# Last layer of a four-layer graph network: two dense layers as three one-pass products each, their steps placed behind chunks 1 to 4

## The diff under test

In the first four of the five rounds the first and second dense layer are computed like the aggregation: the weights are split once into `w_hi` and `w_lo`, the aggregated block into `agg_hi` (ScalarE) and `agg_lo` (VectorE), the first hidden layer into `hidden_hi` and `hidden_lo`, and each product is three fp32r matmuls. The third dense layer, and the whole last round, stay as they are. The steps of ScalarE move from behind chunks 1, 3, 5, 7 to behind 1, 2, 3, 4, and those of VectorE from behind 3, 5, 7 to behind 1, 2, 3, 4, 7; TensorE's stay behind 0, 2, 4. A wait of ScalarE for the block before (`temps_free`) is dropped. The two buffers of each split lie over the pairs `agg_pair` and `t45`.

```diff
-ACT_STAGES, DVE_STAGES = {1: 0, 3: 1, 5: 2, 7: 3}, {3: 0, 5: 1, 7: 2}
+ACT_STAGES = {1: 0, 2: 1, 3: 2, 4: 3}
+DVE_STAGES = {1: 0, 2: 1, 3: 2, 4: 3, 7: 4}
+LAST_STAGES = {1: 0, 3: 1, 5: 3, 7: 4}
...
+                def three(o, i, hi, lo):
+
+                    w_of = w_hi[:, 2 * (r % 2) + i, :]
+                    mm(o, w_of, hi, stop=False)
+                    mm(o, w_of, lo, start=False, stop=False)
+                    mm(o, w_lo[:, 2 * (r % 2) + i, :], hi, start=False).then_inc(mm_done, 1)
+
                 def first(b):
-                    pe.wait_ge(agg_copied, b + (MLP0 * BLOCKS + n + 1))
-                    mm(e[0][:, :], weight(k), aggT[:, :]).then_inc(mm_done, 1)
...
+                    pe.wait_ge(w_split, 2)
+                    pe.wait_ge(dve_part, 2 * b + (BLOCKS + 2 * n + 1))
+                    three(e[0][:, :], 0, agg_hi[:, :], agg_lo[:, :])
 
                 def second(b):
-                    pe.wait_ge(dve_part, 2 * b + (BLOCKS + 2 * n + 1))
-                    mm(e[1][:, :], weight(k + 1), t[0][:, :]).then_inc(mm_done, 1)
...
+                    pe.wait_ge(dve_part, 2 * b + (BLOCKS + 2 * n + 2))
+                    three(e[1][:, :], 1, hidden_hi[:, :], hidden_lo[:, :])
 
                 def third(b):
-                    pe.wait_ge(dve_part, 2 * b + (BLOCKS + 2 * n + 2))
+                    pe.wait_ge(second_made, b + (n + 1))
...
# ScalarE, mlp(r, b, stage)
                 if stage == 0:
                     aggregated(p, b)
-                    nc.scalar.activation(aggT[:, :], acc[:, b % 2, :],
+                    copied = aggT if r == ROUNDS - 1 else agg_hi
+                    nc.scalar.activation(copied[:, :], acc[:, b % 2, :],
                                          ACT.Copy).then_inc(agg_copied, 1)
-                    temps_free(p, b)
...
+                elif stage == 2:
+                    if r == ROUNDS - 1:
+                        return
+                    act.wait_ge(hidden_made, b + (r * BLOCKS + 1))
+                    nc.scalar.activation(hidden_hi[:, :], t[0][:, :],
+                                         ACT.Copy).then_inc(hidden_rounded, 1)
...
+            for i, k in enumerate((W_UV, W_VU)):
+                nc.scalar.activation(w_hi[:, 2 * i:2 * i + 2, :], w[:, k:k + 2, :],
+                                     ACT.Copy).then_inc(w_rounded, 1)
...
# VectorE, mlp(r, b, stage)
+                if stage == 0:
+                    if r == ROUNDS - 1:
+                        return
+                    dve.wait_ge(agg_copied, b + (p * BLOCKS + 1))
+                    tt(agg_lo[:, :], acc[:, b % 2, :], agg_hi[:, :].bitcast(FP32),
+                       ALU.subtract).then_inc(dve_part, 1)
+                    return
+                if stage in (1, 3):
+                    k = stage // 2
+                    dve.wait_ge(hidden_lin, 2 * b + (2 * r * BLOCKS + k + 1))
...
+                if stage == 2:
+                    if r == ROUNDS - 1:
+                        return
+                    dve.wait_ge(hidden_rounded, b + (r * BLOCKS + 1))
+                    tt(hidden_lo[:, :], t[0][:, :], hidden_hi[:, :].bitcast(FP32),
+                       ALU.subtract).then_inc(dve_part, 1)
                     return
...
+            for i, k in enumerate((W_UV, W_VU)):
+                dve.wait_ge(w_rounded, i + 1)
+                tt(w_lo[:, 2 * i:2 * i + 2, :], w[:, k:k + 2, :], w_hi[:, 2 * i:2 * i + 2, :].bitcast(FP32),
+                   ALU.subtract).then_inc(w_split, 1)
```

More of the change, by code:

```diff
@@ L208, in build @@
         result = x_gru
-        w = sb("w", W_ALL, P)
+        w, w_at = sb_at("w", W_ALL, P)
+        w_hi = over("w_hi", w_at, 4, P)
+        w_lo = over("w_lo", w_at + 4 * P * 4, 4, P)
         cols = sb("cols", C_ALL)
@@ L226, in build @@
         t = [pair[:, i, :] for pair in (t01, t23, t45) for i in range(2)]
+        agg_hi, agg_lo = over("agg_hi", agg_at, BW), over("agg_lo", agg_at + 4 * BW, BW)
+        hidden_hi, hidden_lo = over("hidden_hi", t45_at, BW), over("hidden_lo", t45_at + 4 * BW, BW)
         adj_hi += [over("adj_hi8", t23_at, HALF_QT, BW), over("adj_hi9", t45_at, HALF_QT, BW)]
@@ L302, in build @@
         hidden_lin = sem("hidden_lin")
+        hidden_made, hidden_rounded = sem("hidden_made"), sem("hidden_rounded")
+        second_made = sem("second_made")
+        w_rounded, w_split = sem("w_rounded"), sem("w_split")
         score_ready = sem("score_ready")
@@ L487, in mlp_slots @@
                 n = r * BLOCKS
-                def first(b):
-                    pe.wait_ge(agg_copied, b + (MLP0 * BLOCKS + n + 1))
-                    mm(e[0][:, :], weight(k), aggT[:, :]).then_inc(mm_done, 1)
-                def second(b):
-                    pe.wait_ge(dve_part, 2 * b + (BLOCKS + 2 * n + 1))
-                    mm(e[1][:, :], weight(k + 1), t[0][:, :]).then_inc(mm_done, 1)
+                def three(o, i, hi, lo):
[3 more added lines that the diff above has]
+                    mm(o, w_lo[:, 2 * (r % 2) + i, :], hi, start=False).then_inc(mm_done, 1)
+                def first(b):
+                    if r == ROUNDS - 1:
+                        pe.wait_ge(agg_copied, b + (MLP0 * BLOCKS + n + 1))
+                        mm(e[0][:, :], weight(k), aggT[:, :]).then_inc(mm_done, 1)
+                        return
+                    pe.wait_ge(w_split, 2)
+                    pe.wait_ge(dve_part, 2 * b + (BLOCKS + 2 * n + 1))
+                    three(e[0][:, :], 0, agg_hi[:, :], agg_lo[:, :])
+                def second(b):
+                    if r == ROUNDS - 1:
+                        pe.wait_ge(hidden_made, b + (n + 1))
+                        mm(e[1][:, :], weight(k + 1), t[0][:, :]).then_inc(mm_done, 1)
+                        return
+                    pe.wait_ge(dve_part, 2 * b + (BLOCKS + 2 * n + 2))
+                    three(e[1][:, :], 1, hidden_hi[:, :], hidden_lo[:, :])
                 def third(b):
-                    pe.wait_ge(dve_part, 2 * b + (BLOCKS + 2 * n + 2))
+                    pe.wait_ge(second_made, b + (n + 1))
                     for q in range(QT):
@@ L696, in aggregated @@
                 act.wait_ge(adj_used, (b + p * BLOCKS) * CHUNKS + CHUNKS)
[L698 to L703, removed]
             def small(n, func):
@@ L910, in mlp @@
                 p = MLP0 + r
+                c = (C_UV, C_VU)[r % 2]
                 if stage == 0:
                     aggregated(p, b)
-                    nc.scalar.activation(aggT[:, :], acc[:, b % 2, :],
+                    copied = aggT if r == ROUNDS - 1 else agg_hi
+                    nc.scalar.activation(copied[:, :], acc[:, b % 2, :],
                                          ACT.Copy).then_inc(agg_copied, 1)
-                    temps_free(p, b)
-                elif stage < 3:
-                    k = stage - 1
+                elif stage in (1, 3):
+                    k = stage // 2
                     act.wait_ge(mm_done, mm_before(p, b) + (k + 1))
-                    c = (C_UV, C_VU)[r % 2] + k
                     nc.scalar.activation(t[2 + k][:, :], e[k][:, :], ACT.Identity,
-                                         bias=cols[:, c:c + 1]).then_inc(hidden_lin, 1)
+                                         bias=cols[:, c + k:c + k + 1]).then_inc(hidden_lin, 1)
+                elif stage == 2:
[4 more added lines that the diff above has]
+                                         ACT.Copy).then_inc(hidden_rounded, 1)
                 elif p == PASSES - 1:
@@ L946, in stages @@
             def stages(r, b):
-                return lambda c: mlp(r, b, ACT_STAGES[c]) if c in ACT_STAGES else None
+                at = LAST_STAGES if r == ROUNDS - 1 else ACT_STAGES
+                return lambda c: mlp(r, b, at[c]) if c in at else None
             act.wait_ge(nodes_loaded, 16)
@@ L1000, in _ @@
                         round_hi(p, b, stages(r, b - 1))
-            for stage in range(4):
+            for stage in range(5):
                 mlp(ROUNDS - 1, BLOCKS - 1, stage)
@@ L1452, in mlp @@
                 p = MLP0 + r
-                if stage < 2:
-                    dve.wait_ge(hidden_lin, 2 * b + (2 * r * BLOCKS + stage + 1))
-                    leaky(t[stage][:, :], t[2 + stage][:, :]).then_inc(dve_part, 1)
+                if stage == 0:
+                    if r == ROUNDS - 1:
+                        return
+                    dve.wait_ge(agg_copied, b + (p * BLOCKS + 1))
+                    tt(agg_lo[:, :], acc[:, b % 2, :], agg_hi[:, :].bitcast(FP32),
+                       ALU.subtract).then_inc(dve_part, 1)
+                    return
+                if stage in (1, 3):
+                    k = stage // 2
+                    dve.wait_ge(hidden_lin, 2 * b + (2 * r * BLOCKS + k + 1))
+                    leaky(t[k][:, :], t[2 + k][:, :])                        .then_inc((hidden_made, second_made)[k], 1)
+                    return
+                if stage == 2:
+                    if r == ROUNDS - 1:
+                        return
```

(8 more changed lines are left out.)

## What the kernel has to compute

```python
def _mlp(x, W1, b1, W2, b2, W3, b3):
    a = jax.nn.leaky_relu
    x = a(x @ W1 + b1, NEG_SLOPE)
    x = a(x @ W2 + b2, NEG_SLOPE)
    return a(x @ W3 + b3, NEG_SLOPE)
u, v = (u_node_feats, v_node_feats)
for _ in range(NUM_ROUNDS):                # 3
    v = _mlp(uv_adj_mat @ u, uv_W1, uv_b1, uv_W2, uv_b2, uv_W3, uv_b3)
    u = _mlp(vu_adj_mat @ v, vu_W1, vu_b1, vu_W2, vu_b2, vu_W3, vu_b3)
return v
```

## The kernel as it stood

| what | value |
|---|---|
| median of three runs | 1927.23 us |
| profiled execution, own time | 1922.29 us |
| its span | 1920.5 us |
| TensorE busy | 1842.1 us (96%) |
| VectorE busy | 1619.5 us (84%) |
| ScalarE busy | 1349.7 us (70%) |
| mean granted TensorE clock | 0.987 |
| chain that ended last | TensorE 70%, VectorE 18%, issue 7% |
| HBM traffic | 284 GB/s over the span |

### Profiler output for the unedited kernel

How to read it: one execution, slowest core, us unless ns; L and a number is a source line. 1 busy time by engine, 2 the same in 40 slices (tenths; PEclk the granted TensorE clock), 3 DMA queues, 4 the chain that set the end, 5 groups by cost and what they waited for, 6 DMA issues and landing times.

```text
span 1920.5 us, 28499 instructions
## 1 busy us (share of the span) xinstructions
PE 1842.1 (96%) x9292; PEld 1454.9 (76%) x9292; DVE 1619.5 (84%) x2614; ACT 1349.7 (70%) x1632; POOL 0.8 (0%) x7
## 2 busy tenths in 40 slices
PE   7999999999959999999999999999999999999997
PEld 3565564667749999999788888888888888888885
DVE  1576675888889999998788888888889988889997
ACT  0564664877779988998677777777777777776774
POOL 0000000000000000000000000000000000000000
PEclk9999999999979999999999999999999999999998
DMA  9766665788825555555899999999999999999992
GB/s 395 290 239 242 218 233 205 288 303 311 299 87 198 189 186 189 182 188 185 291 343 341 341 347 346 341 341 343 341 343 341 341 344 341 342 347 349 353 354 103
DMA packets 75803, 545.40 MB, mean 284 GB/s; under 512 B 8544, under 2 KB 8544, under 8 KB 9824
## 3 DMA queue, kind: packets, MB, share of 16 engines
q1 hardware_dynamic: 75744, 544.58, 77.5%
HBM read 542.45 MB, written 2.10 MB: 284 GB/s over the span
## 4 chain that ended last, share of the span: by engine, by line
PE 70%; DVE 18%; issue 7%; ACT 2%; DMA 1%; DVEq 1%; SPq 0%; ACTq 0%
PE acc L409 59%; PE epi L409 11%; DVE ring L1028 6%; DVE adj_lo L1028 3%; DVE ring L1397 2%; DVE t L1034 1%; DVE work L1031 1%; DMA ring<-in_adj 1%; PE epi L621 1%; DVE sc L1028 1%; DVE stats L1048 0%; DVE x_gru L1031 0%; ACT t L741 0%; DVE t L1028 0%; DVE stats L1175 0%
## 5 line engine op out<-in xcount | busy, mean ns | idle before, releaser
L1028 DVE TENSOR_TENSOR adj_lo<-ring,adj_hi 128x1024 fp32r<-128x1024 f32 x780 | 902.5, 1218 | 137.4 <-ACT adj_hi L936 134.1
L936 ACT ACTIVATE adj_hi<-ring 128x1024 fp32r<-128x1024 f32 x780 | 771.8, 1050 | 106.2 <-PE acc L409 98.4
L409 PE MATMUL acc<-adj_hi,value_hi 128*128 128x512 f32 x1280 | 534.4, 418 | 4.4 <-DVE adj_lo L1028 4.4
L409 PE MATMUL acc<-adj_hi,value_lo 128*128 128x512 f32 x1280 | 501.1, 391 | 0.0
L409 PE MATMUL acc<-adj_lo,value_hi 128*128 128x512 f32 x1280 | 500.0, 391 | 0.0
L409 PEld LDWEIGHTS acc<-adj_hi,value_hi 128*128 128x128 f32 x1280 | 240.8, 188 | 71.3 <-DVE adj_lo L1028 15.5
L409 PEld LDWEIGHTS acc<-adj_lo,value_hi 128*128 128x128 f32 x1280 | 240.9, 188 | 66.4 <-issue 18.7
L409 PEld LDWEIGHTS acc<-adj_hi,value_lo 128*128 128x128 f32 x1280 | 240.6, 188 | 51.3
L871 ACT ACTIVATE ring<-ring,minus_max 128x2048 f32<-128x2048 f32 x64 | 128.3, 2005 | 29.8 <-DVE minus_max L1397 28.8
L1028 DVE TENSOR_TENSOR ring<-ring,xT 128x1536 f32<-128x1536 f32 (+2 forms) x65 | 146.5, 2254 | 2.2 <-ACT work L881 2.0
L409 PE MATMUL acc<-x_gru,pair 128*128 128x128 f32 x1024 | 126.4, 279 | 12.7 <-ACT pair L900 12.5
(11 more groups left out here) (187 smaller groups left out, 1978.5 us busy)
## 6 DMA issues: line engine op xcount, KB each, us to landing
ring<-in_adj SPq DMA_DIRECT2D x448, 1024.0 KB, 4.8
ring<-in_adj_rows SPq DMA_DIRECT2D x64, 1024.0 KB, 5.1
xT<-in_x_feats SPq DMA_DIRECT2D x1, 2048.0 KB, 25.9
out<-x_gru SPq DMA_DIRECT2D x8, 256.0 KB, 5.3
x_in<-in_x_nodes SPq DMA_DIRECT2D x1, 1792.0 KB, 9.0
w<-in_weights SPq DMA_DIRECT2D x1, 1024.0 KB, 13.0
brow<-in_rows SPq DMA_DIRECT2D x1, 320.0 KB, 13.3
x_in<-in_x_nodes SPq DMA_DIRECT2D x1, 256.0 KB, 3.1
```

The costliest lines, as they stand in the source:

```text
L409: return nc.tensor.matmul(o, lhsT, rhs, start=start, stop=stop)
L936: nc.scalar.activation(adj_hi[hi_buffer(p, c, h)][:, :, :], ring[:, c, part, :], ACT.Copy).then_inc(hi_ready, 1)
L1028: return v.tensor_tensor(o, a, b, op)
```

## On the chip

About level: a run takes 0.49% less time than it did.

| | before | after |
|---|---|---|
| median | 1923.32 us (7 runs) | 1914.26 us (7 runs) |
| range | 1920.60 to 1927.78 | 1911.35 to 1917.75 |
| profiled execution, its own time | 1922.29 us | 1912.87 us |
| its span | 1920.5 us | 1911.1 us |

The ratio is 0.9951 with a 95% interval of 0.9936 to 0.9966: faster by 0.5%.

A forecast was written before the change was run, and what follows sets the result against it. TensorE was taken to bound the kernel in the last layer. Shorter products gave 0.36 x 32 blocks = 11.5 us, less 1 us for weight splitting and stalls: likeliest 1917 us, range 1909 to 1931.

The forecast's parts named there:

- The sum: Last layer, TensorE: each changed product falls from 0.86 to 0.68 us, 0.18 us twice a block, 11.5 us over 32 blocks.
- The cadence: TensorE, last layer: one-pass matmuls start some 0.226 us apart, so three cost 0.68 us.
- The idle time: VectorE idles 2.18 us in one place of a block; the first added subtraction, 0.69 us, was to fall there.
- about 1.5 us more lag: VectorE in the last layer would run about 1.5 us further behind, with TensorE waiting for no more than single steps.
- 23.6 us of work in a block of 24.0: VectorE, working about 22.2 us of a 24.4 us block, would with two added subtractions work 23.6 of 24.0.
- The strongest counter-case: Chunks 1 to 4: VectorE loses about 1 us a block waiting, block grows 0.2 us, about 1934 us; slower by over 0.3%: 0.17.
- The 1 us taken off: 1 us subtracted from the gain for splitting the weights once and short stalls at round borders, which no row prices.

## Review

### Why the prediction was right, and where single steps missed

The two dense layers that were full float32 products are three one-pass products each in four of five rounds, and that alone made the kernel 0.5% faster (1923.32 to 1914.26 us, ratio 0.9951, 0.9936 to 0.9966). TensorE bounds the last layer, and each product takes 0.69 us of it instead of 0.86. The forecast was 1917 us, 10.2 below the 1927.23 us that three runs had given; seven runs gave 1923.32, and the measured fall is 9.1 us.

- **The sum.** The prediction took 0.86 us from the starts of neighbouring matmuls and 0.68 for three steps of the cadence, 0.18 us twice in each of 32 blocks, 11.5 us. The 32 blocks took 784.06 us before and 772.55 after, 11.51 us less. With the new placement and full products they took 784.06 us again, and with the short products and VectorE's two subtractions left out 772.54. So the gain is the products', and neither the placement nor VectorE's added work has a part in it. The step was right, but that it hits to the hundredth is luck: the starts are read to 0.01 us, which is 0.6 us over 64 products, and the 0.69 measured at the product itself would give 10.9. The blocks themselves were put 0.1 us too short on both sides, 24.4 and 24.0 for 24.50 and 24.14; they were counted from the records of 100 us, and the difference does not depend on it. The Trainium skill, FP8 and Floating Point Precision, section TensorE Precision Notes, says that true float32 takes four passes through the array; 0.86 us is 3.8 cadences of 0.227, so the traces bear that out but for a fifth of a cadence.

- **The cadence.** The prediction read 0.226 us from one-pass matmuls of 512 columns at granted clock 1.00; in the new kernel 18 steps from start to start take 4.08 us (1516.00 to 1520.08), 0.2267 each. The Trainium skill, TensorE: Matmul & The Clock Gate, section "Wait — 56ns, not 53.3ns?", gives 215.7 ns for that size at 2.4 GHz. The measurement decides: by the page a product would come down to 0.65 us, an estimate, and here it is 0.69.

- **The idle time.** "The first subtraction falls into that idle time" was the wrong picture. VectorE's pause of 2.18 us vanished as a whole; the engine ran 1.9 us later against ScalarE's copy (1.28 us behind its start instead of 0.59 ahead of it) and made the subtraction then, ending at 1507.34 for a product that started at 1507.99. The forecast of about 1.5 us more lag was near, and so was 23.6 us of work in a block of 24.0: a block of 24.14 less VectorE's three pauses is 23.5. TensorE was spared by what was left: `agg_lo` and `hidden_lo` ended 0.65 and 0.63 us ahead of their products (1507.99, and 1513.52 against 1514.15), and 0.42 and 0.40 ahead of the weight loads that wait for them (1507.76, 1513.92).

- **The strongest counter-case.** It had VectorE lose 1 us a block waiting in the chain, for 24.6 us a block. It waits 0.25 to 0.26 us in two places and 0.17 in a third, 0.7 in all, and the block stayed at 24.14. The fear was sound in kind: with the same steps put behind chunks 1, 3, 4 and 5 TensorE's weight load waited 1.45 us a block for the rest of the hidden layer (31.9 us in 22 blocks), the block took 25.45 us and the kernel 1959.75, 1.8% slower than before the change. The placement earns nothing, but steps that come too late turn the gain into a loss. The short products with the steps behind their old chunks (1, 3, 5, 7 and 3, 5, 7) were not run.

- **The 1 us taken off.** The prediction took 1 us off the gain for splitting the weights and for stalls at round borders. Neither was there. Ahead of the split (ScalarE's rows at about 329 us) and behind it (a VectorE row at 365.25 before and 364.60 after) the new kernel led by 0.62 and 0.65 us, and blocks at round borders kept their mean. So the term was wrong, and that it brought the forecast nearer to the measured fall is luck. What did lower the 11.51 us to 9.4 between the two profiles was something else: 1.29 us ahead of the last layer, and 0.82 at its very end. The first is scatter as far as the profiles tell: the first copy of the last layer stands at 948.95, 950.24, 953.14, 956.06, 950.04 and 951.50 us in six profiles, in no order with what was changed. The second is the clock at the last products, told below.

### What to carry to other kernels

Where TensorE is busy without a gap, price a full float32 product by the starts of its neighbours against three steps of the one-pass cadence, and the difference is the gain (here 0.36 us a block for two products), provided the parts are there when the product's turn comes. Ask for each added step on another engine when it ends against the start of the weight load that waits for it, not how busy the engine is: at 96% busy VectorE cost nothing, and at 91%, with the steps of both engines one chunk later, the block took 1.3 us more. A margin of 0.4 us is small: a further 0.6 us of work there took back 6.8 of the 11.5 us (32 blocks in 779.35 us).

### What the runs showed of the hardware

- Between these profiles most of the scatter lies ahead of the last layer. Its 32 blocks took 784.06 us in two kernels and 772.55 and 772.54 in two others, while the point where they begin moved over 7.1 us (948.95 to 956.06) in six profiles. Its cause is open.

- The granted clock changes what the last few products cost, and it was not the same from profile to profile. Behind the last block TensorE only waits for ScalarE and VectorE between three products. Before the change the second of them took 1.12 us, and after it 1.90, and all that follows moved by as much:

```profile
1908.05 1.12 PE L409 MATMUL epi<-t,w 128*128 128x512 f32 x2 [1.50 <-DVE t L1034]
```

```profile
1897.82 1.90 PE L420 MATMUL epi<-t,w 128*128 128x512 f32 x2 [1.50 <-DVE t L1064]
```

  In the stretch of five us around it the mean granted clock is 1.00 before (1905 to 1910 us) and 0.80 after (1895 to 1900), so part of it ran at the lower of the two levels, 1.2 GHz. What TensorE did ahead of both is alike: one product of 1.12 to 1.13 us and pauses of 0.69 and 1.50 us. In the kernel without VectorE's two subtractions the third product, which takes 2.08 us in both of these, took 1.16. The Trainium skill, TensorE: Matmul & The Clock Gate, section "What's actually happening", says of the rise of the clock after a kernel's start that its point varies from run to run, as it is not tied to that start. Here it is the fall at a kernel's end whose point varies, by 0.8 us on the time of one and the same product.
